# Graph attention on one core: a chunk's result stored, and x reloaded, by ScalarE instead of SyncE, with the chunks written out

## The chip, the cores and the metric

The kernel runs on one core of a Trainium2 chip. The metric is the device time of one execution in microseconds (us), the median of several runs; smaller is better. Five engines work side by side: TensorE (PE), VectorE (DVE), ScalarE (ACT), GpSimd (POOL) and SyncE (SP). SP does no arithmetic; it waits on semaphores and issues DMA transfers. ACT can issue transfers too, and the two have a queue each.

## The reference

A graph attention layer with 8 heads on 6144 nodes, a residual and a layer norm:

```python
h = (x @ W.T + b).reshape(N, H, DH).transpose(1, 0, 2)          # N=6144, H=8, DH=64
a = jnp.einsum('hnd,hdk->hnk', h, aw)
scores = jax.nn.leaky_relu(a[:, :, 0][:, :, None] + a[:, :, 1][:, None, :], 0.2)
mask = (adj > 0)[None, :, :]
p = jax.nn.softmax(jnp.where(mask, scores, NEG), axis=2)
p = jnp.where(mask, p, 0.0)
out = jnp.einsum('hij,hjd->hid', p, h)                          # to (N, H*DH)
return _layernorm(x + out, axis=-1)
```

## The kernel before

A first block (`project_block`) projects x and prepares per-node factors; it ends at about 200 us. The rest (`attend_block`) is what the change touches.

The 6144 nodes i of the output are cut into 6 chunks of 1024. A chunk runs through the 8 heads. One head of one chunk is a **frame**, so there are 48 frames; the text names them by chunk and head, both counted from 0, and "the second head" is head 1. In a frame the neighbours j go by in 48 tiles of 128. For each tile a **word** is made, a 128x1024 table of masked, unnormalized attention weights, and PE multiplies it with the values (16 matmuls a tile, 768 a frame, into `acc`). Words lie in a ring of 12, so a word for tile k may be written when PE is done with tile k-12. Most words are made by DVE in one instruction. Twelve of the 48 (tiles 2, 6, 10, 14, 18, 22, 26, 30, 34, 38, 43, 46, called a = 0 to 11) are made by ACT in two instructions, L618 and L620, and masked by POOL, L787. From the second chunk on tile 40 is made by ACT and POOL too.

The masks of the next chunk are made on the way. SP loads a 128x1024 block of the adjacency matrix into `raw`, a ring of 2 (L521, 512 KB each); ACT turns it into bytes (L609) in `make_mask`. Chunk 0 makes 6 masks in each frame. Chunks 1 to 4 make 8 in each of the heads 1 to 6, none in the heads 0 and 7. The last chunk makes none. Mask k of a frame stands behind word a = k + 2 on ACT. The load of mask k's block waits until mask k - 2 has been made.

When a chunk's last head is through, its result `res` is normalized during the first head of the next chunk: DVE takes moments, ACT and POOL apply them (L652, L837). Then the 2048 KB of `res` are stored (`store`, L577), and x of the new chunk is loaded over it (L583). In the kernel before, SP does both in `first_head_done`, which stands between the code of the first and of the second head. Behind it on SP stand, for the second head, the load of the score row for the frame after (`s_sb`, L499), the load of the values for the frame after (`vals`, L502, 1560 KB) and the rest of the mask loads. The first two mask loads of the second head stand ahead of it.

Each engine writes its own program and they meet at semaphores. `over_frames` lays out the frames for ACT, DVE, POOL and SP: chunk 0, then a hardware loop over the chunks 1 to 4, two to an iteration, then chunk 5. Inside a chunk ACT and SP have the heads written out; DVE and POOL loop over heads 1 to 6, two to an iteration. PE has one loop over all frames.

Of the kernel before, what the change touches and what calls it, by code (L numbers as in the profile page):

```python
# [366 lines left out]
def attend_block(nc, ctx, t, keep):  # L367
# [105 lines left out]
    def over_frames(engine, frame, first_head_done, chunk_done, heads_unrolled=False):  # L473

        def chunk(c, odd, first, last):
            frame(c, 0, c * HEADS, odd, 0, follows=not first, last=False)
            first_head_done(c, not first)
            if heads_unrolled:
                for h in range(1, HEADS):
                    frame(c, h, c * HEADS + h, odd, h % 2, follows=True, last=last and h == HEADS - 1)  # L480
                return
            with engine.Fori(0, (HEADS - 2) // 2) as n:
                for k in range(2):
                    frame(c, n * 2 + (k + 1), c * HEADS + n * 2 + (k + 1), odd, 1 - k, follows=True, last=False)
            frame(c, HEADS - 1, c * HEADS + HEADS - 1, odd, 1, follows=True, last=last)

        chunk(0, 0, True, False)
        with engine.Fori(0, (CHUNKS - 2) // 2) as m:
            for k in range(2):
                chunk(m * 2 + (k + 1), 1 - k, False, False)  # L490
        chunk(CHUNKS - 1, 1, False, True)
        chunk_done()

    with nc.Block() as block:

        @block.sync
        def _(sp):
            def load_s(f, slot):
                sp.dma_start(s_sb[:, slot, :], s_frames[bass.ds(f, 1), :].broadcast_to([P, CHUNK])).then_inc(s_loaded[slot], 16)  # L499

            def load_values(head, slot):
                sp.dma_start(vals[:, slot, :, :], t["values"][bass.ds(head, 1)].rearrange("o p t c -> (o p) t c")  # L502
                             ).then_inc(vals_loaded, 16)

            def store_values(head, slot):
                sp.dma_start(t["values"][bass.ds(head, 1)].rearrange("o p t c -> (o p) t c"), vals[:, slot, :, :]
                             ).then_inc(vals_stored[slot], 16)

            def load_pieces(f, h, q):

                if f or q > 1:
                    sp.wait_ge(pieces_scaled, f * PIECES + 2 * q)
                sp.dma_start(h_piece[:, q % 2, :, :].rearrange("p t d -> p (t d)"),
                             t["h"][h + 1, :, q * 2 * PIECE:(q + 1) * 2 * PIECE, :].rearrange("p t d -> p (t d)")
                             ).then_inc(pieces_loaded[q % 2], 16)

            def load_raw(c, h, k):

                j = mask_tile(c, h, k)
                sp.wait_ge(masks_made, c * TILES + j + 1)  # L520
                sp.dma_start(raw[:, k % RAW, :],  # L521
                             adj_tiles[bass.ds(j, 1), :, bass.ds((c + 1) * CHUNK, CHUNK)]
                             .rearrange("o j i -> (o j) i")).then_inc(raw_loaded[k % RAW], 16)

            def frame(c, h, f, odd, h_odd, follows, last):
                splits = splits_next(c, h)
                masks = masks_in(c, h)
                after = masks_in(c, h + 1) if h + 1 < HEADS else 0
                if after and not masks:
                    for k in range(RAW):  # L530
                        load_raw(c, h + 1, k)
                if not last:

                    sp.wait_ge(pool_words, f * POOL_FRAME + 1)
                    sp.sem_inc(sp_waited, 1)
                    sp.wait_ge(swing_words, f + 1)
                    sp.sem_inc(sp_waited, 1)
                    sp.wait_ge(s_placed, f + 1)
                    sp.sem_inc(sp_waited, 1)
                    load_s(f + 1, 1 - h_odd)  # L540
                    if not splits:
                        sp.wait_ge(tiles_done, f * TILES + RING)
                        sp.sem_inc(sp_waited, 1)
                        if first_chunk(c):
                            for k in range(2):
                                sp.wait_ge(vals_stored[k], 16 * HEADS // 2)
                        sp.wait_ge(vals_loaded, (f + 1) * 16)
                        load_values(0 if h == HEADS - 1 else h + 1, 1 - h_odd)
                if splits:

                    for k in range(RAW, 2 * RAW):
                        load_raw(c, h, k)
                    load_pieces(f, h, 2)
                    for k in range(2 * RAW, masks):
                        load_raw(c, h, k)
                    load_pieces(f, h, 3)
                    for k in range(RAW if after else 0):
                        load_raw(c, h + 1, k)
                    if splits_next(c, h + 1):
                        for q in range(2):  # L560
                            load_pieces(f + 1, h + 1, q)
                    sp.wait_ge(dens_placed, f + 1)
                    sp.sem_inc(sp_waited, 1)
                    sp.wait_ge(rests_split, (f + 1) * PIECES + 2)
                    sp.sem_inc(vals_loaded, 16)
                    store_values(h + 1, 1 - h_odd)
                else:
                    for k in range(RAW, masks):
                        load_raw(c, h, k)
                    for k in range(RAW if masks and after else 0):  # L570
                        load_raw(c, h + 1, k)

            def store(c):
                sp.wait_ge(normed, (c + 1) * (CT - POOL_NORM))
                sp.sem_inc(sp_waited, 1)
                sp.wait_ge(pool_normed, (c + 1) * POOL_NORM)
                sp.dma_start(out_chunks[bass.ds(c, 1)].rearrange("o i t f -> (o i) t f"), res[:, :, :]).then_inc(stored, 16)  # L577

            def first_head_done(c, follows):
                if follows:  # L580
                    store(c - 1)
                    sp.wait_ge(stored, c * 16)
                sp.dma_start(res[:, :, :], x_chunks[bass.ds(c, 1)].rearrange("o i t f -> (o i) t f")).then_inc(res_loaded, 16)  # L583

            sp.sem_inc(s_loaded[0], 16)
            sp.sem_inc(vals_loaded, 16)
            store_values(0, 0)
            for q in range(2):
                load_pieces(0, 0, q)
            for k in range(RAW):  # L590
                load_raw(0, 0, k)
            over_frames(sp, frame, first_head_done, lambda: store(CHUNKS - 1), heads_unrolled=True)
            sp.wait_ge(stored, CHUNKS * 16)

        @block.scalar
        def _(act):
# [51 lines left out]
            def norm_out(c, tiles):  # L648

                act.wait_ge(shifts_set, c + 1)  # L650
                for k in tiles:
                    nc.scalar.activation(res[:, k, :], res[:, k, :], ACT.Identity, bias=shift[:, k:k + 1],  # L652
                                         scale=rstd[:, k:k + 1]).then_inc(normed, 1)

            def lead_piece(f, slot, p):

                act.wait_ge(pieces_scaled, f * PIECES + (p + 3))
                nc.scalar.activation(vals[:, slot, p * PIECE:(p + 1) * PIECE, 0:DH], y[:, p % 2, :, :], ACT.Copy).then_inc(leads_split, 1)
# [6 lines left out]
            def frame(c, h, f, odd, h_odd, follows, last):  # L665
# [3 lines left out]
                for a in range(POOL_FRAME):  # L669
                    unmasked(f, h, h_odd, a)  # L670
                    if a == 1:
                        if follows:
                            take_sums(f - 1)
                        if masks:
                            act.wait_ge(pool_words, f * POOL_FRAME + 1)
                            act.wait_ge(swing_words, f + 1)
                        if splits:
                            if h_odd or follows:
                                act.wait_ge(vals_stored[1 - h_odd], (f + h_odd) * (16 // 2))
                            place_dens(h + 1, 1 - h_odd)  # L680
                    if a == 5 and not last:
                        act.wait_ge(dve_words, f * DVE_FRAME + 1)
                        place(f + 1, 1 - h_odd)
# [13 lines left out]
            def chunk_done():  # L697
                take_sums(frames - 1)
                deviate(CHUNKS - 1)
                norm_out(CHUNKS - 1, range(CT - POOL_NORM))  # L700

            act.wait_ge(eps_set, 1)
            place(0, 0)
# [271 lines left out]
```

## Time and profile before

| what | value |
|---|---|
| time, median of 3 runs | 2373.05 us (2370.26 to 2373.05) |
| time of the profiled execution | 2371.26 us |
| its span, first to last instruction | 2369.3 us |
| PE busy | 2277.7 us (96%) |
| DVE / ACT / POOL busy | 2210.5 / 1864.0 / 1634.8 us |
| DMA | 316.93 MB, mean 134 GB/s |

Busy times are unions over the span. A busy engine can still be held back now and then; the view that shows it is the one by frame. In the rows below a frame's bounds are the starts of its first matmul and of the next frame's first.

### The profile page before, as it was taken

To read this page: it belongs to the slowest core of one execution; us is meant where nothing else is said; L and a number is where in the kernel's file an instruction comes from. 1 tells how busy PE (TensorE), PEld (TensorE's weight loads), DVE (VectorE), ACT (ScalarE), POOL (GpSimd) and SP (SyncE) were. 2 spreads that over 40 slices of the span, in tenths; PEclk is the share of its full clock that TensorE was granted. 3 is DMA by queue.
4 is the path that set the end of the run, shared out by engine and by line. 5 is a ranking of instruction groups with operands and counts; after the bars stand their busy time and mean duration, and the time that the engine had idled before them with its cause. 6 is when DMAs were issued, how large, how long until landed. Compare 5 with 4: busy or idle time off the path is not lost.

```text
span 2369.3 us, 92640 instructions
## 1 busy us (share of the span) xinstructions
PE 2277.7 (96%) x37253; PEld 2179.6 (92%) x37253; DVE 2210.5 (93%) x2066; ACT 1864.0 (79%) x1829; POOL 1634.8 (69%) x994
## 2 busy tenths in 40 slices
PE   8995999999899999899999899999899999999996
PEld 3445999999899999899999899999899999999996
DVE  5779999999899999999999999999999999999995
ACT  2337899887899887899887799987799987877774
POOL 5664899986566766576766576766576666666764
PEclk9997999999999999999999999999999999999998
DMA  8985455451544430544441445431444431211100
GB/s 283 302 278 171 158 184 157 142 171 63 178 161 144 132 134 36 178 152 147 131 140 39 163 131 164 147 116 62 154 139 160 144 107 62 107 61 47 36 36 35
DMA packets 110975, 316.93 MB, mean 134 GB/s; under 512 B 7856, under 2 KB 45104, under 8 KB 104752
## 3 DMA queue, kind: packets, MB, share of 16 engines
q1 hardware_dynamic: 91504, 278.49, 35.4%
q10 hardware_dynamic: 19392, 37.75, 4.7%
q14 instruction: 74, 0.61, 0.1%
q8 instruction: 5, 0.08, 0.0%
HBM read 278.07 MB, written 38.14 MB: 133 GB/s over the span
## 4 chain that ended last, share of the span: by engine, by line
PE 76%; DVE 4%; DMA 4%; issue 3%; ACT 2%; POOL 1%; SPq 0%; DVEq 0%; POOLq 0%; ACTq 0%
PE acc L891 38%; PE acc L893 38%; DVE word L713 3%; DMA raw<-adj_t_dram 3%; DMA out_dram<-res 1%; POOL word L787 1%; DVE moments L723 1%; ACT word L618 1%; ACT word L620 0%; POOL res L837 0%; ACT res L652 0%; DVE spread L728 0%; SPq L502 0%; ACT mask_bytes_odd L609 0%; DVEq L712 0%
## 5 line engine op out<-in xcount | busy, mean ns | idle before, releaser
L891 PE MATMUL acc<-vals,word 128*128 x18432 | 2108.3, 221 | 44.8 <-POOL word L787 29.7
L893 PE MATMUL acc<-vals,word 128*128 x18432 | 2108.1, 220 | 0.0
L891 PEld LDWEIGHTS acc<-vals,word 128*128 128x128 bf16 x18432 | 1806.0, 98 | 49.1 <-issue 48.1
L893 PEld LDWEIGHTS acc<-vals,word 128*128 128x128 f16 x18432 | 1811.0, 98 | 0.0
L713 DVE SCALAR_TENSOR_TENSOR word<-s_ps,r_word,mask_bytes_even 128x1024 f32<-128x1024 f32 x848 | 1021.3, 1274 | 36.5 <-PE acc L893 32.5
L713 DVE SCALAR_TENSOR_TENSOR word<-s_ps,r_word,mask_bytes_odd 128x1024 f32<-128x1024 f32 x840 | 1013.2, 1273 | 39.1 <-PE acc L893 36.6
L618 ACT ACTIVATE word<-s_sb,neg_r_word 128x1024 f32<-128x1024 f32 x576 | 659.7, 1145 | 199.0 <-PE acc L893 196.5
L787 POOL TENSOR_TENSOR word<-word,mask_bytes_odd 128x1024 f32<-128x1024 f32 x288 | 581.4, 2020 | 312.7 <-ACT word L620 312.2
L787 POOL TENSOR_TENSOR word<-word,mask_bytes_even 128x1024 f32<-128x1024 f32 x288 | 581.3, 2020 | 239.4 <-ACT word L620 238.6
L620 ACT ACTIVATE word<-word,r_word 128x1024 f32<-128x1024 f32 x576 | 663.0, 1151 | 18.7
L609 ACT ACTIVATE mask_bytes_odd<-raw,step 128x1024 uint8<-128x1024 int32 (+1 forms) x144 | 163.4, 1135 | 27.3 <-DMA raw<-adj_t_dram 27.2
L347 PE MATMUL ps_h<-w_t,x_t 128*128 128x512 f32 x384 | 166.8, 597 | 9.5 <-DMA w_t<-w_t_dram 7.7
L347 PEld LDWEIGHTS ps_h<-w_t,x_t 128*128 128x128 f32 x384 | 73.4, 192 | 102.0 <-issue 101.5
L176 POOL TENSOR_TENSOR product<-h,att_row 128x1024 f32<-128x1024 f32 x48 | 113.2, 2361 | 64.9 <-DVE h L246 64.9
L200 ACT ACTIVATE mask_bytes_even<-raw,step 128x1024 uint8<-128x1024 int32 (+1 forms) x48 | 55.1, 1148 | 117.2 <-DMA raw<-adj_t_dram 96.2
L609 ACT ACTIVATE mask_bytes_even<-raw,step 128x1024 uint8<-128x1024 int32 (+1 forms) x96 | 108.9, 1135 | 21.6 <-DMA raw<-adj_t_dram 21.5
L640 ACT ACTIVATE sums<-acc 128x390 f32<-128x390 f32 x144 | 65.1, 459 | 60.0 <-PE acc L893 60.0
L816 POOL TENSOR_TENSOR sums<-sums 128x520 f32<-128x520 f32 x48 | 53.7, 1119 | 24.7 <-ACT sums L640 24.7
L830 POOL TENSOR_TENSOR res<-res,sums 128x512 f32 (+1 forms) x48 | 57.1, 1190 | 9.7 <-POOL sums L825 9.2
L825 POOL TENSOR_TENSOR sums<-sums,inv 128x512 f32<-128x512 f32 x48 | 50.3, 1048 | 14.4 <-DVE inv L720 14.4
L255 DVE TENSOR_REDUCE score<-product 128x1024 f32 (+1 forms) x48 | 58.1, 1210 | 0.9 <-POOL product L176 0.9
L808 POOL TENSOR_TENSOR y_piece<-h_piece,scaled_g 128x384 f32<-128x384 f32 x56 | 47.1, 841 | 11.4 <-POOL vals L799 11.4
(68 smaller groups left out, 528.0 us busy)
## 6 DMA issues: line engine op xcount, KB each, us to landing
raw<-adj_t_dram SPq DMA_DIRECT2D x240, 512.0 KB, 3.8
vals<-values_dram SPq DMA_DIRECT2D x40, 1560.0 KB, 6.5
raw<-adj_t_dram ACTq DMA_DIRECT2D x48, 512.0 KB, 5.7
s_sb<-s_rows_dram SPq DMA_DIRECT2D x48, 512.0 KB, 3.6
values_dram<-vals SPq DMA_DIRECT2D x8, 1560.0 KB, 6.1
x_t<-x_t_dram SPq DMA_DIRECT2D x48, 256.0 KB, 5.5
h_dram<-h ACTq DMA_DIRECT2D x12, 1024.0 KB, 7.6
res<-x_dram SPq DMA_DIRECT2D x6, 2048.0 KB, 9.5
```

The costliest lines, as they stand in the source:

```text
L176: nc.gpsimd.tensor_tensor(product[:, k % 2, :, :].rearrange("p w (h d) -> p w h d", h=HEADS), h_of(k).unsqueeze(1).broadcast_to([P, 2, HEA ...
L255: nc.vector.tensor_reduce(at(score, i, slice(None)), product[:, k % 2, :, :].rearrange("p w (h d) -> p (w h) d", h=HEADS), AX.X, ALU.add). ...
L347: last = nc.tensor.matmul(ps_h[k % 2][:, :], x_t[:, k, kb, :], w_t[:, kb, :], start=kb == 0, stop=kb == KB - 1)
L609: nc.scalar.activation(mask_of(1 - odd, j), raw[:, k % RAW, :], ACT.Sigmoid, bias=step[:, 0:1], scale=2 * HALF_STEP, saturate=False).then_ ...
L618: nc.scalar.activation(out, s_sb[:, h_odd, :], ACT.Relu, bias=neg_r_word[:, at_r]).then_inc(excess_set, 1)
L620: nc.scalar.activation(out, out, ACT.Identity, bias=r_word[:, at_r]).then_inc(maxed, 1)
L640: nc.scalar.activation(sums[:, b * PER_BANK:b * PER_BANK + n, :], acc[b][:, 0:n * PAIR].rearrange("p (t c) -> p t c", t=n), ACT.Copy).then ...
L713: nc.vector.scalar_tensor_tensor(out=word[:, k % RING, :], in0=s_ps[h_odd][:, :], scalar=r_word[:, bass.ds(h * TILES + k, 1)], in1=mask[od ...
L787: nc.gpsimd.tensor_tensor(tile, tile, mask_of(odd, k), ALU.mult).then_inc(pool_words, 1)
L830: nc.gpsimd.tensor_tensor(cols, cols, head_out, ALU.add).then_inc(heads_added, 1)
L891: nc.tensor.matmul(out, hi[:, i * P:(i + 1) * P], v, start=first and place == 0, stop=False, skip_group_check=True)
L893: last = nc.tensor.matmul(out, lo[:, i * P:(i + 1) * P], v, start=False, stop=True, skip_group_check=True)
```

## The change

Two things change. In `over_frames` the loop over chunks 1 to 4 goes, and all six chunks are written out, for ACT, DVE, POOL and SP. DVE and POOL keep their loops over heads, PE is untouched. And the store of `res` and the load of x move from SP to ACT: the store into the second head, a = 1, behind the reading of the accumulators (`take_sums`); the load into a = 3 of the second head, where ACT waits for the store to have landed; in chunk 0 the load stands at a = 3 of the first head and waits for nothing.

```diff
         chunk(0, 0, True, False)
-        with engine.Fori(0, (CHUNKS - 2) // 2) as m:
-            for k in range(2):
-                chunk(m * 2 + (k + 1), 1 - k, False, False)
+        for c in range(1, CHUNKS - 1):
+            chunk(c, c % 2, False, False)
         chunk(CHUNKS - 1, 1, False, True)
...
-            def store(c):
-                sp.wait_ge(normed, (c + 1) * (CT - POOL_NORM))
-                sp.sem_inc(sp_waited, 1)
-                sp.wait_ge(pool_normed, (c + 1) * POOL_NORM)
-                sp.dma_start(out_chunks[bass.ds(c, 1)].rearrange("o i t f -> (o i) t f"), res[:, :, :]).then_inc(stored, 16)
-
-            def first_head_done(c, follows):
-                if follows:
-                    store(c - 1)
-                    sp.wait_ge(stored, c * 16)
-                sp.dma_start(res[:, :, :], x_chunks[bass.ds(c, 1)].rearrange("o i t f -> (o i) t f")).then_inc(res_loaded, 16)
...
-            over_frames(sp, frame, first_head_done, lambda: store(CHUNKS - 1), heads_unrolled=True)
+            over_frames(sp, frame, lambda c, follows: None, lambda: None, heads_unrolled=True)
...
+            def store(c):
+
+                act.wait_ge(normed, (c + 1) * (CT - POOL_NORM))
+                act.sem_inc(act_waited, 1)
+                act.wait_ge(pool_normed, (c + 1) * POOL_NORM)
+                act.dma_start(out_chunks[c], res[:, :, :]).then_inc(stored, 16)
+
+            def load_res(c):
+
+                if c:
+                    act.wait_ge(stored, c * 16)
+                act.dma_start(res[:, :, :], x_chunks[c]).then_inc(res_loaded, 16)
...
                         if follows:
                             take_sums(f - 1)
+                        if h == 1 and c:
+                            store(c - 1)
...
+                    if a == 3 and h == (1 if c else 0):
+                        load_res(c)
...
                 norm_out(CHUNKS - 1, range(CT - POOL_NORM))
+                store(CHUNKS - 1)
```

On SP, before, between the first and the second head of a chunk in the loop (the last rows of the first head, then `first_head_done`, then the second head):

```order
L502 DMA vals<-values_dram 128x6240 [waits vals_loaded]
L574 REGISTER_ALU
L576 REGISTER_ALU [waits normed]
L577 ISA [waits pool_normed]
L577 DMA out_dram<-res 128x8x512
L582 REGISTER_ALU
L583 ISA [waits stored]
L583 DMA res<-x_dram 128x8x512
L534 ISA
L536 REGISTER_ALU [waits pool_words]
L499 ISA [waits swing_words,s_placed]
L499 DMA s_sb<-s_rows_dram 128x1024
```

At the same place of SP now, from the two early mask loads of the first head to the mask loads of the second:

```order
L520 DMA raw<-adj_t_dram 128x1024 [waits masks_made] x2
L498 DMA s_sb<-s_rows_dram 128x1024 [waits pool_words,swing_words,s_placed]
L501 DMA vals<-values_dram 128x6240 [waits tiles_done,vals_loaded]
L498 DMA s_sb<-s_rows_dram 128x1024 [waits pool_words,swing_words,s_placed]
L501 DMA vals<-values_dram 128x6240 [waits tiles_done,vals_loaded]
L520 DMA raw<-adj_t_dram 128x1024 [waits masks_made] x8
```

Nothing stands between the two heads any more, and the waits for `normed`, `pool_normed` and `stored` are gone from SP.

On ACT now, in the second head, from the reading of the accumulators (a = 1) to the third mask (a = 4); line numbers are those of the changed kernel, in which L605 and L607 are the L618 and L620 of before and L596 is L609:

```order
L627 ACTIVATE sums<-acc 128x260 [waits tiles_done]
L647 DMA out_dram<-res 128x8x512 [waits normed,pool_normed]
L605 ACTIVATE word<-s_sb,neg_r_word 128x1024 [waits tiles_done,swing_words,pool_words]
L607 ACTIVATE word<-word,r_word 128x1024 [waits excess_set]
L596 ACT_TABLE_LOAD [waits raw_loaded0]
L596 ACTIVATE mask_bytes_even<-raw,step 128x1024
L605 ACTIVATE word<-s_sb,neg_r_word 128x1024 [waits tiles_done]
L607 ACTIVATE word<-word,r_word 128x1024 [waits excess_set]
L653 DMA res<-x_dram 128x8x512 [waits stored]
L596 ACTIVATE mask_bytes_even<-raw,step 128x1024 [waits raw_loaded1]
L605 ACTIVATE word<-s_sb,neg_r_word 128x1024 [waits tiles_done]
L607 ACTIVATE word<-word,r_word 128x1024 [waits excess_set]
```

The two DMA rows are new; before, the L609 row of the second mask followed the word directly.

On DVE before, at the end of the loop's body (the last words of an even chunk's last head, then the way back to the loop's head, where the next chunk's first words stand):

```order
L713 SCALAR_TENSOR_TENSOR word<-s_ps,r_word,mask_bytes_even 128x1024 [waits tiles_done]
L712 REGISTER_ALU
L713 SCALAR_TENSOR_TENSOR word<-s_ps,r_word,mask_bytes_even 128x1024 [waits tiles_done]
L488 REGISTER_ALU
L488 COMPARE_AND_BRANCH
```

The L488 rows are gone from the changed program; chunk 3's first words follow chunk 2's last ones in line.

## Rows read from the trace of the kernel before

**Rows 1.** Windows, one per frame: us, busy (count) by engine, PEclk, DMA share, GB/s

```profile
249.98:296.94 46.96, 44.19 (x772) 43.62 (x770) 45.78 (x41) 38.86 (x44) 39.79 (x32) 1.00 0.55 182
296.94:340.72 43.78, 43.78 (x772) 43.61 (x769) 43.15 (x38) 38.95 (x44) 40.92 (x33) 1.00 0.50 156
559.52:603.84 44.32, 43.78 (x771) 43.61 (x769) 44.03 (x52) 36.54 (x39) 30.75 (x21) 1.00 0.14 51
603.84:656.59 52.75, 45.91 (x768) 45.74 (x769) 45.84 (x40) 40.55 (x40) 31.09 (x18) 0.94 0.57 197
1276.53:1323.91 47.38, 44.13 (x771) 43.61 (x769) 47.35 (x54) 36.53 (x39) 30.70 (x21) 1.00 0.13 48
2041.26:2084.88 43.62, 43.62 (x768) 43.62 (x769) 43.62 (x38) 31.73 (x31) 30.98 (x18) 1.00 0.39 141
...
sum 210.45, PE 185.33 PEld 184.65 DVE 183.34 ACT 162.34 POOL 124.30; mean PE 46.33 PEld 46.16 DVE 45.84 ACT 40.58 POOL 31.07
```

**Rows 2.** Waits of PE, all frames: us in total, times, longest us

```profile
PE acc L891 <- POOL word L787: 29.7, 9, 6.8
```

**Rows 3.** Timeline of ACT, chunk 1, second head: start, us, [idle before <-releaser]

```profile
603.02 1.14 ACT L640 ACTIVATE sums<-acc 128x390 f32<-128x390 f32 x3
...
609.92 1.15 ACT L620 ACTIVATE word<-word,r_word 128x1024 f32<-128x1024 f32 x1
...
613.19 1.15 ACT L620 ACTIVATE word<-word,r_word 128x1024 f32<-128x1024 f32 x1
625.07 1.15 ACT L609 ACTIVATE mask_bytes_even<-raw,step 128x1024 fp8e4<-128x1024 int32 x1 [10.74 <-DMA raw<-adj_t_dram]
...
627.29 1.15 ACT L620 ACTIVATE word<-word,r_word 128x1024 f32<-128x1024 f32 x1
```

**Rows 4.** Timeline of POOL, the same head, the word of tile 22

```profile
628.62 2.01 POOL L787 TENSOR_TENSOR word<-word,mask_bytes_odd 128x1024 f32<-128x1024 f32 x1 [12.09 <-ACT word L620]
```

**Rows 5.** Timeline of SP's DMA issues between the two heads

```profile
601.19 0.42 SPq L577 DMA_DIRECT2D out_dram<-res  x1
608.80 0.39 SPq L583 DMA_DIRECT2D res<-x_dram  x1
...
611.67 0.55 SPq L521 DMA_DIRECT2D raw<-adj_t_dram  x1
```

**Rows 6.** Page, part 6: DMA issues, count, KB each, median us to landing

```profile
vals<-values_dram SPq DMA_DIRECT2D x40, 1560.0 KB, 6.5
...
res<-x_dram SPq DMA_DIRECT2D x6, 2048.0 KB, 9.5
out_dram<-res SPq DMA_DIRECT2D x6, 2048.0 KB, 7.4
```

**Rows 7.** Window in which transfers stood one behind another: last column GB/s

```profile
616.00:622.90 6.90, 6.90 (x125) 6.90 (x123) 6.90 (x7) 0.00 (x0) 0.53 (x1) 1.00 1.02 408
```

**Rows 8.** Window at the start of chunk 3's second head: PEclk is the third last

```profile
1324.90:1328.30 3.40, 3.40 (x35) 3.40 (x33) 3.40 (x4) 3.34 (x4) 3.11 (x4) 0.51 0.89 317
```

**Rows 9.** Timelines of DVE and ACT around chunk 3's first head

```profile
1269.08 1.29 DVE L713 SCALAR_TENSOR_TENSOR word<-s_ps,r_word,mask_bytes_odd 128x1024 f32<-128x1024 f32 x1 [1.97 <-PE acc L893]
...
1311.17 1.67 DVE L734 SCALAR_TENSOR_TENSOR shift<-spread,rstd 128x8 f32<-128x8 f32 x1
...
1312.88 1.52 ACT L652 ACTIVATE res<-res,shift,rstd 128x512 f32<-128x512 f32 x2 [2.25 <-DVE shift L734]
```

**Rows 10.** Timelines of SP and ACT in chunk 0, end of first head, second head

```profile
247.55 0.44 SPq L583 DMA_DIRECT2D res<-x_dram  x1
...
263.14 1.15 ACT L609 ACTIVATE mask_bytes_odd<-raw,step 128x1024 uint8<-128x1024 int32 x1 [3.07 <-DMA raw<-adj_t_dram]
```

**Rows 11.** Single DMA issues, windows 53.9:54.1, 56.2:56.4, 21.9:22.1: us to landing

```profile
h_dram<-h ACTq DMA_DIRECT2D x1, 1024.0 KB, 6.2
...
x_t<-x_t_dram SPq DMA_DIRECT2D x1, 256.0 KB, 7.3
...
x_t<-x_t_dram SPq DMA_DIRECT2D x1, 256.0 KB, 2.7
```

## Prediction

> **What bounds the kernel now.** I began with the windows by frame. PE needs 43.62 us for a frame when nothing holds it: the last chunk's second head shows that, with PE busy from end to end [rows 1]. A tile is then 43.62 / 48 = 0.909 us. So PE sets the pace, and only frames that take longer have something to give. The second head of chunk 1 takes 52.75 us, and the second heads of chunks 1 to 4 take 210.45 us together: 35.97 us above 4 x 43.62. Two single frames stand out besides: chunk 0's second head, 46.96 against 43.78 for the frame behind it, and chunk 3's first head, 47.38 against 44.32 in chunk 1. The sum of what can be won is 35.97 + 3.18 + 3.06 = 42.2 us.
>
> The waits of PE say on whom it waits: mostly on POOL's masked words, up to 6.8 us at once [rows 2]. In chunk 1's second head PE idles 52.75 - 45.91 = 6.84 us; it is due at tile 22 at 603.84 + 22 x 0.909 = 623.83 and goes on at 630.67. POOL's word of that tile ends at 630.63 [rows 4] and had waited 12.09 us for ACT. ACT had sat idle for 10.74 us before the third mask, waiting for its block of the adjacency matrix [rows 3]. SP issued that block only at 611.67 [rows 5]: it first waited for the store's landing (601.19 to 608.80), then reloaded x, and the block queued behind 2048 KB of x, the score row and the values. The remaining 52.75 - 43.62 - 6.84 = 2.3 us of the frame are PE at half its clock after the gap: the frame's mean is 0.94, and a stretch of the same kind in chunk 3 shows 0.51, which is 1.2 of 2.4 GHz [rows 1, 8].
>
> **The change: the mask loads.** With store and reload off SP, SP reaches the second head's loads early: the score row in the first head already, the values when the first head's last tile is done, the blocks as each mask is made. What replaces SP's waiting is ACT's: its store at a = 1 waits for nothing (POOL and ACT have normalized by 601.19, when SP could issue it), but its reload at a = 3 waits for the store's landing, and behind it on ACT stand masks and words for which POOL and PE wait. I follow the second head of chunk 1.
>
> The values and the store are both released when the first head's accumulators are complete, while ACT reads them between 603.02 and 604.16 [rows 3]; I take 603.4. I assume that the values go first, since SP's wait ends on the same event and has one step less behind it. Alone the values land after 6.5 us and a store after 7.4 [rows 6]. Transfers that queue move 408 GB/s [rows 7], so 2048 KB (2.10 MB) are 5.1 us and 512 KB are 1.3. The store behind the values lands at 603.4 + 6.5 + 5.1 = 615.0. The lower end, with the store first, is 610.8.
>
> ACT has made tile 14's word at 609.92 + 1.15 = 611.07. From a mask's start to the start of L620 of the word behind it are 627.29 - 625.07 = 2.2 us, and from there to PE's start 630.67 - 627.29 = 3.4. The issue takes 0.4 as on SP [rows 5]. So: 615.0 + 0.4 + 2.2 + 3.4 = 621.0 for tile 18, where PE is due at 603.84 + 18 x 0.909 = 620.2. **Gap 0.8 us**; a store that has landed by 614.2 costs nothing.
>
> Tile 22 is in time (its block was queued before the reload): L620 at 617.6 + 1.15 + 2.2 = 620.95, PE at 624.35, due at 624.64. For tile 26 the fourth mask's block counts. It is issued when the second mask is made, after the reload of x. ACT is ready for it at 620.95 + 1.15 + 1.0 (score row) = 623.1. The reload is issued at 615.2 and takes 9.5 us as it does now, or 7.4 like a store if transfers just before it keep the queue going [rows 6]; the block lands 1.3 behind it, at 626.0 or 623.9. With 2.2 + 3.4 PE starts at 631.6 or 629.5, and is due at 624.64 + 3.64 = 628.28: a gap of 3.3 or 1.2. No row says which; I take the middle, **2.2 us**.
>
> Does the clock fall after such gaps? It did in all four long ones, and at the start of chunk 3's second head for 3.4 us [rows 8], which loses 1.7; it did not in chunk 0's second head, whose window shows 1.00 although 46.96 - 44.19 = 2.8 us are idle [rows 1]. I count **1.7 us**, between 0 and 2.3. A second head then takes 43.62 + 0.8 + 2.2 + 1.7 = 48.3, four of them 193.3: a gain of 17.2 us. The ends: no gap at all, 36.0 us; gaps of 0.8 and 3.3 with 2.3 of clock, 10.4 us.
>
> In the last chunk's second head nothing is to be won, since no masks are made, but the wait is there too. Its store lands at about 2041.26 - 0.4 + 11.6 = 2052.5; with 0.4, one L618 of 1.2 and 3.4 PE could have tile 18 at 2057.5, and is due at 2041.26 + 18 x 0.909 = 2057.6. I count 0, at most 1.
>
> **Chunk 0.** SP's reload stands ahead of the second head's loads at 247.55, and a mask waits 3.07 us for its block [rows 10]. ACT's reload stands at a = 3 of 12 of the first head, so it has most of a frame to land before the second begins. There it delays a block by a transfer's 5.1 us, less than the two masks (eight tiles, 7.3 us) by which the ring runs ahead. The frame should take what the next does: a gain of 3.2 us, at least 0.
>
> **The written-out chunks.** On PE's path the loop shows once, where it turns from chunk 2 to chunk 3. DVE starts the new chunk's first word after 1.97 us of idle, which no other chunk's start shows. DVE stays about 1.5 us late through its moments; its `shift` then takes 1.67 us, ACT idles 2.25 for it [rows 9], and PE pays 3.06 in that frame [rows 1]. Without the turn chunk 3 should be like chunk 1: 3.1 us, at least 0. Register instructions that go from ACT and SP lie beside waits: ACT is busy 40.55 of 52.75 us there. They count nothing. At the kernel's end the same store follows the same waits: nothing.
>
> **Sum.** 17.2 + 3.2 + 3.1 = 23.5 us off the profiled execution's 2371.26 (its span and 2.0 around it): 2347.8. The median of the runs stands 1.8 above that execution, so I say **2348**. All gains at their ends: 2371.3 - 42.2 = 2329, and 2371.3 - 10.4 = 2361.
>
> **The rivals.** *The store goes ahead of the values.* Release is within a few tenths of a microsecond. It lands at 610.8, before ACT asks. The fourth mask's block is then behind 2048 + 1560 + 512 + 2048 KB, with its own 512 6.84 MB: 16.8 us, with 2.3 of latency (7.4 - 5.1) at 622.5. PE's gap is 0.6, the clock stays, and the time is 2371.3 - 4 x 8.4 - 6.3 = 2331.
>
> *The queues share instead of standing in line.* My chain takes transfers of both queues in order of issue. For that speaks the projection: a 256 KB load on SP's queue, issued 2.3 us after a 1024 KB store on ACT's, landed after 7.3 us, later than the store, where alone it takes 2.7 [rows 11]. If they share, the reload doesn't hold the mask's block: its 512 KB at half rate are 2.6 us and it is there by 623. The store shares with the values and the third block and lands by 616.0: gap 1.8, and 2371.3 - 4 x 7.2 - 6.3 = 2336. The Trainium skill (DMA: Bandwidth & Descriptors, "Queues, rings and completion order") states that each DMA engine goes round-robin over the queues it has work for, packet by packet; by that rule this rival is what happens. The load in the projection does not agree with it, so I give it less than the line.
>
> *The stall only moves.* The bytes ahead of the fourth block are the same as now, so PE might still lose 9 us per second head: 2371.3 - 6.3 = 2365. Against it: ACT makes one more mask and word before it meets that block.
>
> *Slower: ACT stuck at the reload.* If the store takes long beside values and blocks, all five second heads pay, the last chunk's too. Each microsecond past 614.2 is one of PE. At a landing 20 us after the issue (623.4) the gap is 9.2, with 2.3 of clock 11.5: 2371.3 + 5 x 11.5 - 36.0 - 6.3 = 2387. It decides from about 17.5 us on; the store takes 7.4 alone, and the reload, with three transfers behind it, 9.5 [rows 6].
>
> **How the numbers follow.** Line, values first: 0.45 (2348, own range 2341 to 2358). Sharing: 0.2. Store first: 0.17. The stall moves: 0.12. Slower: 0.06. The range 2331 to 2360 holds the first three. A measurement of this kernel can tell about 0.2%, 4.7 us, from no change. Faster 0.88, same 0.06, slower 0.06.
>
> **What would show it.** In the second heads of chunks 1 to 4: windows near 48 us; ACT idle before the second mask, ended by the store, and again before the fourth, ended by its block; the gaps of PE at tiles 18 and 26 instead of 22. Chunk 3's first head near 44.3, chunk 0's second near 43.8. I am wrong if the store lands before 611 or after 617, if the fourth block doesn't wait behind x, or if new gaps open in DVE where the code is written out.

## The result and the profile after

The changed kernel takes 2354.11 us (median of 4 runs, 2352.6 to 2355.55) against 2372.62 us for the kernel before beside it (4 runs, 2370.26 to 2373.05): a ratio of 0.9924 with a 95% interval of 0.9907 to 0.9941. It is faster, by 18.5 us, inside the range of the prediction and 6 us above its number. The profiled execution took 2355.35 us with a span of 2353.5, 15.8 less than the span before.

The windows by frame of the kernel after, in the columns of [rows 1] (PE's busy time stands behind the length, PEclk third last): chunk 0's first two heads, the second heads of chunks 1 and 2, the first two heads of chunk 3, the second heads of chunk 4 and of the last chunk. The sum is over the second heads of chunks 1 to 4.

```profile
202.84:251.22 48.38, 47.10 (x768) 46.57 (x769) 48.38 (x41) 42.78 (x46) 39.46 (x30) 0.91 0.64 216
251.22:295.08 43.86, 43.86 (x772) 43.61 (x770) 43.86 (x39) 38.97 (x44) 40.77 (x33) 1.00 0.49 153
...
602.14:651.79 49.65, 46.49 (x769) 46.33 (x770) 45.89 (x40) 40.58 (x40) 30.47 (x18) 0.93 0.63 212
957.77:1007.53 49.76, 45.76 (x769) 45.25 (x769) 45.80 (x39) 40.38 (x40) 29.83 (x18) 0.97 0.62 211
1269.18:1313.51 44.33, 43.78 (x772) 43.62 (x769) 44.04 (x52) 36.54 (x39) 30.84 (x21) 1.00 0.13 48
1313.51:1362.85 49.34, 45.76 (x769) 45.24 (x770) 45.95 (x40) 40.39 (x40) 29.85 (x18) 0.97 0.63 213
1668.82:1718.45 49.63, 45.70 (x768) 45.18 (x769) 45.82 (x40) 40.39 (x40) 29.82 (x18) 0.97 0.63 212
2024.42:2069.05 44.63, 43.78 (x768) 43.62 (x769) 44.63 (x39) 31.50 (x31) 31.05 (x18) 1.00 0.41 142
...
sum 198.38, PE 183.70 PEld 182.00 DVE 183.45 ACT 161.74 POOL 119.97; mean PE 45.93 PEld 45.50 DVE 45.86 ACT 40.43 POOL 29.99
```

Against [rows 1] the four second heads gave back 210.45 - 198.38 = 12.1 us, chunk 0's second head 3.1, chunk 3's first head 3.05. The last chunk's second head lost 1.0. One frame moved that was not on the prediction's list: chunk 0's first head takes 48.38 us, where the kernel before shows

```profile
202.67:249.98 47.31, 46.03 (x768) 45.50 (x769) 47.31 (x40) 42.66 (x46) 40.35 (x30) 0.94 0.56 181
```

Together 12.1 + 3.1 + 3.05 - 1.0 - 1.1 = 16.1, which is the 15.8 of the spans but for 0.3.

The stall has moved from tile 22 to tile 18 of the same frames, and from SP to ACT. ACT's timeline in chunk 1's second head, in the columns of [rows 3] (L605 and L607 are the L618 and L620 of before):

```profile
601.73 0.42 ACTq L647 DMA_DIRECT2D out_dram<-res  x1
...
608.23 1.15 ACT L607 ACTIVATE word<-word,r_word 128x1024 f32<-128x1024 f32 x1
615.55 0.37 ACTq L653 DMA_DIRECT2D res<-x_dram  x1
616.05 1.15 ACT L596 ACTIVATE mask_bytes_even<-raw,step 128x1024 uint8<-128x1024 int32 x1 [6.67 <-DMA out_dram<-res]
...
618.27 1.15 ACT L607 ACTIVATE word<-word,r_word 128x1024 f32<-128x1024 f32 x1
...
625.08 1.15 ACT L596 ACTIVATE mask_bytes_even<-raw,step 128x1024 uint8<-128x1024 int32 x1 [1.48 <-DMA raw<-adj_t_dram]
```

ACT has tile 14's word ready at 609.38, comes to its reload, and stands 6.67 us until the store has landed at 615.53. POOL's word of tile 18 waits for ACT, and PE for POOL:

```profile
619.60 2.01 POOL L792 TENSOR_TENSOR word<-word,mask_bytes_odd 128x1024 f32<-128x1024 f32 x1 [8.04 <-ACT word L607]
```

The waits of ACT and of PE in the whole kernel after (us in total, times, longest) have this stall in each of the five second heads, the last chunk's being the one on a word:

```profile
ACT mask_bytes_odd L596 <- DMA out_dram<-res: 14.7, 2, 7.4
ACT mask_bytes_even L596 <- DMA out_dram<-res: 13.4, 2, 6.7
...
ACT word L605 <- DMA out_dram<-res: 7.3, 1, 7.3
...
PE acc L896 <- POOL word L792: 16.1, 7, 3.8
```

Cut at PE's gap, the windows of chunk 1's second head show the gap (0.25 us busy in 3.40, so 3.15 idle) and then PE at half of its clock, 1.2 of 2.4 GHz, for the 5.1 us behind it:

```profile
602.14:618.50 16.36, 16.36 (x288) 16.35 (x288) 16.36 (x16) 9.56 (x11) 6.91 (x5) 1.00 0.83 274
618.50:621.90 3.40, 0.25 (x5) 0.09 (x2) 3.40 (x4) 3.37 (x4) 2.01 (x1) 0.82 1.03 394
621.90:624.30 2.40, 2.40 (x24) 2.40 (x25) 2.40 (x3) 1.70 (x2) 1.44 (x1) 0.50 1.03 393
624.30:627.00 2.70, 2.70 (x28) 2.70 (x27) 1.49 (x2) 1.92 (x2) 0.57 (x1) 0.50 0.58 225
```

Why the store takes so long is seen in the DMA issues of that moment, each by itself. SP's values and ACT's store were issued 0.03 us apart (601.70 and 601.73; the last column is us to landing):

```profile
out_dram<-res ACTq DMA_DIRECT2D x1, 2048.0 KB, 13.8
vals<-values_dram SPq DMA_DIRECT2D x1, 1560.0 KB, 7.3
...
res<-x_dram ACTq DMA_DIRECT2D x1, 2048.0 KB, 12.0
...
raw<-adj_t_dram SPq DMA_DIRECT2D x1, 512.0 KB, 7.7
```

The last two are the reload, issued at 615.55, and the fourth mask's block, issued at 617.23, behind it. The block landed at 625.0, 2.6 us ahead of the reload (627.6). The two queues are not served in order of issue. In the window 605 to 608, with values on SP's queue (q1) and store on ACT's (q10), the view by queue shows packets, MB and share:

```profile
q1 hardware_dynamic: 76, 0.95, 89.7%
q10 hardware_dynamic: 74, 0.15, 12.9%
```

As many packets of the one as of the other, but one of the values has 0.95 MB / 76 = 12.5 KB and one of the store 2.0 KB. So the values take six times the bytes, and until 608 little of the store's 2.10 MB had moved (window 603 to 608):

```profile
q10 hardware_dynamic: 80, 0.16, 8.4%
```

The Trainium skill (DMA: Bandwidth & Descriptors, "Queues, rings and completion order") says that each DMA engine goes round-robin over its queues, a packet from each at a time; the counts from 605 on agree with it.

The store also begins late. From 602 to 604.8, that is up to 3.1 us behind its issue, only the values' queue shows packets:

```profile
q1 hardware_dynamic: 45, 0.56, 77.3%
```

In all five second heads the store's first packet comes 3.0 to 3.1 us after its issue; in the kernel with the values last, below, it comes after 0.9. Why it begins late no run shows.

### The profile page after: what moved, and what is told of

Same layout as the page of the kernel before. It is cut to its first block, busy times and chain, and to the rows that moved or that the text cites. A ratio compares the mean times of both kernels' runs of the same rounds, so it can differ in the third digit from the quotient of the medians.

```text
span 2353.5 us, 90382 instructions
## 1 busy us (share of the span) xinstructions
PE 2278.1 (97%) x37253; PEld 2178.4 (93%) x37253; DVE 2209.5 (94%) x2066; ACT 1863.5 (79%) x1829; POOL 1636.0 (70%) x994
## 4 chain that ended last, share of the span: by engine, by line
PE 77%; DVE 5%; DMA 3%; ACT 3%; issue 2%; POOL 1%; ACTq 0%; POOLq 0%
PE acc L896 39%; PE acc L898 38%; DVE word L718 4%; DMA out_dram<-res 3%; ACT word L605 1%; ACT res L639 1%; DVE moments L728 1%; ACT word L607 1%; POOL word L792 1%; DMA raw<-adj_t_dram 0%; DVE spread L733 0%; ACT mask_bytes_even L596 0%; ACT mask_bytes_odd L596 0%; ACT sums L627 0%; ACTq L653 0%
## 5 line engine op out<-in xcount | busy, mean ns | idle before, releaser
L896 PE MATMUL acc<-vals,word 128*128 x18432 | 2107.2, 221 | 29.7 <-POOL word L792 16.1
L605 ACT ACTIVATE word<-s_sb,neg_r_word 128x1024 f32<-128x1024 f32 x576 | 659.8, 1145 | 202.8 <-PE acc L898 192.7
L607 ACT ACTIVATE word<-word,r_word 128x1024 f32<-128x1024 f32 x576 | 663.0, 1151 | 18.7
L596 ACT ACTIVATE mask_bytes_odd<-raw,step 128x1024 uint8<-128x1024 int32 (+1 forms) x144 | 163.5, 1135 | 22.9 <-DMA out_dram<-res 14.7
L596 ACT ACTIVATE mask_bytes_even<-raw,step 128x1024 uint8<-128x1024 int32 (+1 forms) x96 | 108.9, 1135 | 16.7 <-DMA out_dram<-res 13.4
L627 ACT ACTIVATE sums<-acc 128x390 f32<-128x390 f32 x144 | 64.8, 459 | 56.4 <-PE acc L898 56.4
L821 POOL TENSOR_TENSOR sums<-sums 128x520 f32<-128x520 f32 x48 | 53.9, 1123 | 22.8 <-ACT sums L627 22.8
L244 DVE TENSOR_TENSOR h_first<-ps_h,bias_row 128x64 f32 (+1 forms) x48 | 10.8, 224 | 47.5 <-PE ps_h L347 30.1
```

The source lines that it names most:

```text
L596: nc.scalar.activation(mask_of(1 - odd, j), raw[:, k % RAW, :], ACT.Sigmoid, bias=step[:, 0:1], scale=2 * HALF_STEP, saturate=False).then_ ...
L605: nc.scalar.activation(out, s_sb[:, h_odd, :], ACT.Relu, bias=neg_r_word[:, at_r]).then_inc(excess_set, 1)
L607: nc.scalar.activation(out, out, ACT.Identity, bias=r_word[:, at_r]).then_inc(maxed, 1)
L627: nc.scalar.activation(sums[:, b * PER_BANK:b * PER_BANK + n, :], acc[b][:, 0:n * PAIR].rearrange("p (t c) -> p t c", t=n), ACT.Copy).then ...
L896: nc.tensor.matmul(out, hi[:, i * P:(i + 1) * P], v, start=first and place == 0, stop=False, skip_group_check=True)
```

## The experiments

**The loop kept, store and reload on ACT.** The edit takes back the first part of the change; the addresses are computed from the loop's register again.

```diff
-        for c in range(1, CHUNKS - 1):
-            chunk(c, c % 2, False, False)
+        with engine.Fori(0, (CHUNKS - 2) // 2) as m:
+            for k in range(2):
+                chunk(m * 2 + (k + 1), 1 - k, False, False)
...
-                act.dma_start(out_chunks[c], res[:, :, :]).then_inc(stored, 16)
+                act.dma_start(out_chunks[bass.ds(c, 1)].rearrange("o i t f -> (o i) t f"), res[:, :, :]).then_inc(stored, 16)
...
```

> ACT issues store and reload as in the changed kernel, but the loop over chunks 1 to 4 is kept. My theory: of the two parts of the change the loop is worth one frame alone. Chunk 3's first head goes back to about 47.4 us from 44.3, every other frame stays as in the changed kernel (second heads 49.3 to 49.8), and the time is 2354 + 3 = 2357. Rival one: written-out code has made ACT's issuing cheap as well, so with registers in it the second heads get longer too, over 50 us, and the time is 2360 or more. Rival two: chunk 3's long frame before was an accident of one execution, not the loop's turn; then nothing changes, 2354.

Measured: 2357.5 us (4 runs), a ratio to before of 0.9941 (0.9925 to 0.9958), 3.4 us above the change. Chunk 3's first head takes 47.70 us again. The four second heads are not each as in the changed kernel, as was expected (they take 47.84 to 50.49 us), but their sum is, 198.00 us; so neither rival holds. DVE's timeline shows the turn at the same place as in [rows 9], an idle of 2.15 us ahead of the chunk's first word, and the slow `shift` behind it:

```profile
1262.11 1.28 DVE L719 SCALAR_TENSOR_TENSOR word<-s_ps,r_word,mask_bytes_odd 128x1024 f32<-128x1024 f32 x1 [2.15 <-PE acc L899]
...
1304.34 1.67 DVE L740 SCALAR_TENSOR_TENSOR shift<-spread,rstd 128x8 f32<-128x8 f32 x1
```

In the changed kernel no idle stands there and the same `shift` takes a tenth:

```profile
1302.26 0.17 DVE L739 SCALAR_TENSOR_TENSOR shift<-spread,rstd 128x8 f32<-128x8 f32 x1
```

The term of 3.1 us for the loop's turn was right in place, and nearly in size: 3.4 us in the frame and in the time.

**Written out, store and reload on SP.** The edit puts `store` and `first_head_done` back on SP, word for word as before, and takes them off ACT.

```diff
...
-            over_frames(sp, frame, lambda c, follows: None, lambda: None, heads_unrolled=True)
+            over_frames(sp, frame, first_head_done, lambda: store(CHUNKS - 1), heads_unrolled=True)
...
-                        if h == 1 and c:
-                            store(c - 1)
...
-                    if a == 3 and h == (1 if c else 0):
-                        load_res(c)
...
```

> The other part alone: chunks written out, SP issues store and reload as before. My theory: chunk 3's first head falls to 44.3, the second heads of chunks 1 to 4 stay at 52.3 to 52.9 and chunk 0's second head at 47, so 2372.6 - 3 = 2369.6. Rival: the write-out frees SP (fewer register instructions between the loads) and gives a good part of the gain; then the second heads fall below 51 and the time is 2362 or less.

Measured: 2367.31 us (10 runs), a ratio of 0.9983 (0.9973 to 0.9993) and 3.8 us below the 2371.06 of the kernel before beside it. Chunk 3's first head takes 44.32 us, the four second heads 208.99 in all with the stall at tile 22. Chunk 0's second head takes 48.23, 1.3 more than before: PE idles 2.45 us for one word in both kernels, but behind it the clock fell here. The same window here and, below it, in the kernel before:

```profile
288.26:291.67 3.41, 3.41 (x34) 3.41 (x33) 1.48 (x2) 1.66 (x3) 3.13 (x3) 0.50 0.25 34
288.26:291.67 3.41, 3.41 (x64) 3.41 (x62) 2.98 (x4) 2.00 (x3) 3.13 (x4) 1.00 0.28 57
```

Against the kernel with the loop kept, the two halves of the change add up: the writing out is worth 3.4 to 3.8 us, the move the rest, 13.2 to 13.6.

**Store first.** ACT issues the store ahead of `take_sums` instead of behind it, so that it goes out before the values.

```diff
                     if a == 1:
-                        if follows:
-                            take_sums(f - 1)
                         if h == 1 and c:
                             store(c - 1)
+                        if follows:
+                            take_sums(f - 1)
```

> The changed kernel with the store one step earlier on ACT: ahead of the reading of the accumulators, at a = 1 of the second head, so ahead of the values on the queues. My theory: what is left in the second heads is ACT's wait for the store's landing, and the landing is late since the values' large packets take most of every turn. The store then has the engines to itself for more than a microsecond and shares only its rest; it lands some 9 us after its issue, before or just after ACT asks. The gap at tile 18 shrinks from 3.4 to under 1 us, four second heads go from 49.6 to about 44 to 45, the last chunk's from 44.6 to 43.6, the time from 2354 to about 2333. Rival: the order doesn't matter, since a store issued 1.4 us earlier still has to share with the values for most of its way; it lands 12 us or more after its issue, the gap at tile 18 stays over 2 us, and the time is 2346 or more.

Measured in a single run: 2339.19 us, between the two forecasts: the store lands as late after its issue as the rival said, and the gap at tile 18 is under 1 us as the theory said. In chunk 1 the store went out at 599.04, 1.34 us ahead of the values (600.38); their times to landing:

```profile
out_dram<-res ACTq DMA_DIRECT2D x1, 2048.0 KB, 12.3
...
vals<-values_dram SPq DMA_DIRECT2D x1, 1560.0 KB, 10.3
```

This tells line from sharing. In a line the store, being first, would have landed in the 7.4 us that it takes alone. It took 12.3, and the values that came later landed 0.6 us earlier (610.7 against 611.3). But the sharing begins late: from the values' issue to 605.0, 4.6 us, only the store's queue moves (window 600.4 to 605), and the last 0.4 MB of the store, beside the values, then take 6.3 us.

```profile
q10 hardware_dynamic: 749, 1.53, 102.4%
```

The earlier issue still helps: counted from the frame's start, the store has landed after 10.5 us (611.3 - 600.8), where the changed kernel takes 13.4. The windows of the first of these heads and the sum of the four:

```profile
600.83:646.73 45.90, 44.13 (x768) 43.61 (x769) 45.19 (x40) 40.39 (x40) 29.79 (x18) 1.00 0.65 221
...
sum 184.58, PE 176.52 PEld 174.46 DVE 181.06 ACT 161.53 POOL 119.21; mean PE 44.13 PEld 43.61 DVE 45.27 ACT 40.38 POOL 29.80
```

PE still idles for 0.2 to 0.7 us at tile 18 and 1.4 to 1.6 at tile 26, and its clock stays at 1.00.

**The values last.** SP loads the third head's values behind the mask loads of the second head (in the last chunk, where there are none, half a frame later).

```diff
-                        load_values(0 if h == HEADS - 1 else h + 1, 1 - h_odd)
+                        if not (c and h == 1):
+                            load_values(0 if h == HEADS - 1 else h + 1, 1 - h_odd)
...
+                    if c and h == 1:
+                        if not masks:
+                            sp.wait_ge(tiles_done, f * TILES + 24 + RING)
+                            sp.sem_inc(sp_waited, 1)
+                        load_values(h + 1, 1 - h_odd)
```

> The changed kernel, with SP's load of the values for the third head (1560 KB) behind the mask loads of the second head instead of ahead of them; in the last chunk, without masks, it waits for half of the frame. My theory, that it is the values that hold up the store: the store lands 7.4 to 9.5 us after its issue instead of 13.8 (in the last chunk 7.4 instead of 12.6), ACT's wait shrinks to under 3 us, PE's gap at tile 18 goes or is under 0.5 us, the second heads are near 44 us, the time about 2332. Rival: a store on ACT's queue lands late by itself or for the mask's block; then it still takes 12 us or more and the frames stay over 48.

Measured in a single run: 2329.91 us. The store, with nothing beside it at first, lands in 7.4 us, as long as on SP's queue [rows 6]:

```profile
out_dram<-res ACTq DMA_DIRECT2D x1, 2048.0 KB, 7.4
```

and PE runs through all five second heads:

```profile
601.64:645.26 43.62, 43.62 (x768) 43.62 (x769) 43.62 (x38) 40.65 (x40) 31.11 (x18) 1.00 0.68 241
...
2000.03:2043.65 43.62, 43.62 (x769) 43.62 (x769) 43.62 (x38) 31.90 (x31) 31.00 (x18) 1.00 0.42 145
```

The same kernel, in five more runs:

> The kernel with the values behind the mask loads, as looked at once before (2329.9), now timed. Theory: all second heads at 43.6, median 2330 within 2, a ratio of 0.982 to 0.983 to the kernel before. Rival (the one look was a lucky one): 2335 or more.

Measured: 2330.13 us (5 runs, 2329.55 to 2330.67), a ratio to before of 0.9826 (0.9813 to 0.9840). It beats both kernels; the four second heads are 174.48 us in all, which is 4 x 43.62.

**The reload two words later.** The store stays, and still shares with the values.

```diff
-                    if a == 3 and h == (1 if c else 0):
+                    if a == (5 if c else 3) and h == (1 if c else 0):
                         load_res(c)
```

> The changed kernel with ScalarE's reload of x two words later in chunks 1 to 5 (a = 5 of the second head instead of a = 3); the store stays where it is and still shares with the values. Theory (PE's gap at tile 18 is ScalarE standing at its wait for the store, not a block of the mask that comes late): ScalarE reaches a = 5 at about 617, 1.5 us after the store has landed at 615.5, so that wait and the gap at tile 18 go; second heads of 43.6 to 45, the last chunk's 43.6, and a time of 2330 to 2338. Rival (the transfers crowd each other wherever the reload stands): the reload, then landing at about 629, collides with later blocks or comes late for GpSimd's sum of residual and head; second heads of 47 or more, and 2345 or more.

Measured in a single run: 2336.53 us. The store now takes 15.4 us in chunk 1, more than the 13.8 after the change, and costs nothing: no wait of ACT for it is left, and PE has no gap at tile 18. It was the engine standing at the wait that cost, not the transfers by themselves. But the rival has a part. The reload goes out later, beside the blocks of the sixth mask and those behind it, and in chunk 2 the worst of them makes PE lose 2.6 us at tiles 34 to 40. There ACT shows

```profile
978.85 1.15 ACT L596 ACTIVATE mask_bytes_odd<-raw,step 128x1024 uint8<-128x1024 int32 x1 [3.57 <-DMA raw<-adj_t_dram]
```

for a block issued at 969.82, 2.6 us behind the reload, that took 8.9 us. The window of that frame:

```profile
952.13:998.37 46.24, 44.13 (x769) 43.62 (x769) 45.13 (x39) 40.51 (x40) 29.79 (x18) 1.00 0.68 227
```

**Back on SP, at other places.** Written out; SP stores ahead of the score row and the values, and reloads behind the fourth mask's load.

```diff
+                if c and h == 1:
+                    store(c - 1)
...
                     for k in range(RAW, masks):
                         load_raw(c, h, k)
+                        if c and h == 1 and k == RAW + 1:
+                            load_res(c)
```

> Written out as the changed kernel, but store and reload are SyncE's again: the store first thing in the second head, ahead of the score row and the values, the reload between the mask loads of the fourth and the fifth mask. Theory (what costs is what stands behind the wait for the landing, not which engine waits): the store lands in 7 to 9 us, SyncE reaches the reload when it has landed, no engine stands for the store; second heads of 43.6 to 46, 2330 to 2338; if a gap is left it is at tile 30, whose mask's block stands behind the reload. Rival (waiting on SyncE is the fault, and ScalarE is needed): second heads of 50 or more as in the kernel written out alone, and 2355 to 2368.

Measured in a single run: 2330.84 us, 0.7 from the best kernel's median. On one queue the order of issue holds: the store took 7.8 us, the values behind it 12.3.

```profile
out_dram<-res SPq DMA_DIRECT2D x1, 2048.0 KB, 7.8
vals<-values_dram SPq DMA_DIRECT2D x1, 1560.0 KB, 12.3
```

SP reaches the reload when the store has landed, and nothing stands for it:

```profile
601.96:645.98 44.02, 43.85 (x768) 43.61 (x769) 44.02 (x39) 40.47 (x40) 29.87 (x18) 1.00 0.68 235
```

So ACT is not needed for the gain. What counts is what stands behind the wait, and on SP before that was every load of the second head but its first two mask blocks.

**The values in six pieces.** The changed kernel, with each load of the values cut along the tiles.

```diff
-                sp.dma_start(vals[:, slot, :, :], t["values"][bass.ds(head, 1)].rearrange("o p t c -> (o p) t c")
-                             ).then_inc(vals_loaded, 16)
+                for g in range(6):
+                    sp.dma_start(vals[:, slot, g * (TILES // 6):(g + 1) * (TILES // 6), :],
+                                 t["values"][bass.ds(head, 1), :, g * (TILES // 6):(g + 1) * (TILES // 6), :]
+                                 .rearrange("o p t c -> (o p) t c")).then_inc(vals_loaded, 16)
...
```

> The changed kernel with each load of the values cut into six transfers of 128 x 2080 bytes, so that its pieces are as large as the store's (2048 bytes) and no longer six times as large. Theory (the two queues take turns piece by piece, so the larger pieces win): the values land 10 us or more after their first issue instead of 7.3 in the second heads of chunks 1 to 4, the store not later than now (13.8) and at best 1 us earlier, since all of these bytes lie ahead of its end in any sharing; time 2350 to 2358. Rival (the queues share by bytes, or the values simply go first): the values land after 7.3 plus the 1.7 us that six issues take, 9 at most.

Measured in a single run: 2345.62 us, below the 2350 to 2358 of the theory. In chunk 1 the last piece of the values landed 12.4 us after the first issue, as the theory has it. The store landed after 12.0 us, where "13.8, at best 1 us earlier" was expected: I had taken all of the bytes in flight to lie ahead of its end, but with equal pieces it ends before the values and the third mask's block. By queue, 608 to 611:

```profile
q1 hardware_dynamic: 305, 0.57, 51.2%
q10 hardware_dynamic: 304, 0.62, 53.6%
```

Again as many packets of each, and now nearly as many bytes. But the rows' size isn't all that changed: SP needs up to 1.67 us to issue a piece, and from 604.2 to 605.4 only the store's queue moves. How much of the 1.8 us by which the store landed sooner is due to the size alone is not shown.

```profile
q10 hardware_dynamic: 239, 0.49, 105.5%
```

The window of that head:

```profile
601.62:648.88 47.26, 44.13 (x769) 43.62 (x769) 45.58 (x40) 40.38 (x40) 29.78 (x18) 1.00 0.63 223
```

## Why the prediction was right, and where it was off

**The direction and the three places were right.** The mask loads stop waiting behind store and reload, chunk 0's second head gains 3.1 us (3.2 said) and chunk 3's first head 3.05 (3.1 said). The values do go ahead of the store, by 0.03 us. ACT's wait for the store is the new stall, with its gap at tile 18, and from the landing to L607 of tile 18 are 618.27 - 615.53 = 2.7 us where 0.4 + 2.2 were reckoned. The kernel with only one half of the change shows that the gains belong to the halves as said.

**The step that failed is "My chain takes transfers of both queues in order of issue".** The queues share, as the second rival had it, but packet by packet and not at equal rates, and a transfer issued shortly behind one on the other queue begins late. That late start is what I took for a line in the projection [rows 11]: behind that load's issue at 56.27, from 57.25 to 59, the trace has packets of ACT's queue alone.

```profile
q10 hardware_dynamic: 412, 0.52, 102.3%
```

What makes the start late stays open. Two of the sum's terms hang on the step.

- *The gap at tile 18, 0.8 us said.* In a line the store lands 11.2 us after the frame's start (615.0 - 603.84). It landed after 13.4 (615.53 - 602.14), since the third mask's block went past it as well as the values. PE idles there for 3.1 to 3.8 us, 14.0 in the four heads where 4 x 0.8 = 3.2 was said.
- *The gap at tile 26, 2.2 us said.* The fourth block went past the reload (landed at 625.0), ACT waited 1.48 us for it, and PE almost nothing (0.3 us, in one of four frames), where 4 x 2.2 = 8.8 was said.

The errors, 10.8 us too little and 8.5 too much, have opposite signs, and that they nearly cancel is luck. PE idles 198.38 - 183.70 = 14.7 us in the four heads; 4 x (0.8 + 2.2) = 12.0 was said. The rest, 183.70 - 4 x 43.62 = 9.2, is mostly the clock, where 4 x 1.7 = 6.8 was said: the clock fell behind the one gap of over 3 us in each of the four heads, and did not behind the two shorter ones in the kernel with the store first. 2.7 + 2.4 is the 5.1 us by which 17.2 was too much. The last step to the median slipped too: 2347.8 and the 1.8 that the median stands above the profiled execution are 2349.6, not 2348.

**The last chunk** lost 1.0 us, the bound that was given with "I count 0". No blocks are loaded there, but the values share with its store too (12.6 us to landing).

**Chunk 0's first head** lost 1.1 us that no step had, and it is all clock: PE idles 1.28 us there in both kernels. The clock is at half from before the frame on, and rises 6.0 us into it before, 8.3 after; 2.3 us more at half are the 1.1. The same window before and, below it, after:

```profile
208.68:211.10 2.42, 2.42 (x46) 2.42 (x44) 2.42 (x3) 1.53 (x2) 2.38 (x2) 1.00 1.00 399
208.68:211.10 2.42, 2.42 (x25) 2.42 (x24) 2.42 (x3) 1.33 (x2) 2.42 (x2) 0.50 1.03 416
```

In the other kernels here the clock rises between 208.6 and 210.7 and the frame took 47.46 to 48.73 us, without a pattern that follows an edit. Whether the change has a part in it stays open.

**The sharing rival's number, 2336, was wrong too**, though sharing is what happened: it reckoned with half rates, let the store land 12.6 us after its issue and counted no fall of the clock. At 13.8 us the gap is over 3 us, and the clock falls. *The slower rival* was the same wait at a longer landing; its place is right, its 17.5 us were not reached.

## What to carry to other kernels

A wait for a landing costs whatever stands behind it on the issuing engine, so look for a place where that engine arrives after the landing, before thinking of another engine: the same work on SP, placed so, is as fast as on ACT. Time a transfer by what is in flight beside it on either queue, and hold back a large load that is not due (here the values of the frame after) until the one that is waited for has landed. Each step is best checked in the frames where it acts; here two errors of opposite sign partly hid each other in the sum.

## What the hardware showed that I had not expected

- Two DMA queues that both moved data alternated packet by packet, whatever the packet's size: 76 and 74 packets in 3 us at 12.5 and 2.0 KB, 305 and 304 at 1.9 and 2.0 KB. Large rows on one queue so held back small ones on the other: the 2048 KB store took 13.8 us beside the values in large rows, 12.0 beside the same in small ones (which also began later), 7.4 alone.
- A transfer issued shortly behind one on the other queue moved nothing at first. First packets came 0.9 us after the issue for a store alone, 3.1 us for the store issued 0.03 us behind the values, 4.8 us for the values issued 1.34 us behind the store.
- The reload of x took 12.0 us at the median on ACT's queue, where the mask blocks issued behind it on SP's go past it, against 9.5 when they stood behind it on one queue [rows 6].
- PE's clock fell to 0.50 behind each gap of 3.1 to 6.8 us in the second heads and stayed at 1.00 in frames with two gaps of up to 1.8 us. Behind the same gap of 2.45 us in chunk 0's second head it stayed in the kernel before and fell in the kernel written out alone.
- The same small DVE instruction, `shift`, took 1.67 us in the frame behind the loop's turn and 0.17 in the written-out kernel. What makes it slow there was not tried.
